# A decoder layer on eight cores: one bias load waited for apart, TensorE run ahead of its first work, and the first queries fetched between two sets of stores

**Profiler page.** The page is one execution under the profiler, slowest core; times in us unless marked ns, Lnnn a source line. Parts: engine busy times, 40 slices in busy tenths (PEclk is TensorE's granted clock), DMA queues, the critical chain, the costliest instruction groups (busy, mean ns, idle before and its releaser), DMA issues. The chain is left out here.

```text
span 473.7 us, 11277 instructions; the slowest of 8 cores (460.1 to 473.7 us)
## 1 busy us (share of the span) xinstructions
PE 407.7 (86%) x4287; PEld 281.6 (59%) x4287; DVE 304.9 (64%) x778; ACT 261.0 (55%) x565; POOL 128.4 (27%) x186
## 2 busy tenths in 40 slices
PE   1294487978999996999999999999976969889897
PEld 1283143545666764666666666766665935476797
DVE  2573054766667774667786766887211899987782
ACT  3132575876767764777887767863005224654740
POOL 3000122132222222222232321330004824562440
PEclk9998555599999997999999999999985989999999
DMA  7998899899999989999899998893872000000002
GB/s 184 261 332 289 241 273 300 277 304 325 290 291 315 305 253 301 281 247 312 268 303 319 314 293 270 283 315 108 254 239 68 0 1 0 1 2 1 0 1 89
DMA packets 49702, 100.77 MB, mean 213 GB/s; under 512 B 7472, under 2 KB 19888, under 8 KB 49392
## 3 DMA queue, kind: packets, MB, share of 16 engines
q1 hardware_dynamic: 39632, 67.80, 42.4%
q0 software_dynamic: 10016, 32.25, 25.4%
HBM read 53.89 MB, written 45.88 MB: 211 GB/s over the span
## 5 line engine op out<-in xcount | busy, mean ns | idle before, releaser
L630 POOL DMA_DIRECT2D bias<-offset_scratch x128 | 68.8, 538 | 245.3 <-DMA offset_scratch<-offs 214.0
L653 DVE CUSTOM_DVE_ANT_0 bias<-ap_s,bias 128x512 f32<-128x512 f32 x128 | 87.9, 687 | 69.8 <-issue 61.9
L729 ACT ACTIVATE bias<-bias,a_low 128x512 f32<-128x512 f32 x128 | 92.4, 722 | 23.5 <-DVE a_low L653 22.8
L780 PE MATMUL ap_r<-table,q_st 64*128 64x320 f32 (+2 forms) x192 | 72.3, 429 | 25.4 <-DMA q_st<-q_scratch 10.7
L800 PE MATMUL ap_t<-identity,bias 128*128 128x128 f32 x512 | 91.7, 306 | 0.4 <-DVE a_probs_t L665 0.4
L665 DVE COPY a_probs_t<-ap_t 128x512 f32<-128x512 f32 x128 | 88.2, 689 | 5.7 <-PE ap_t L800 5.6
L856 PEld LDWEIGHTS ap_rel<-a_probs_t,rel_w 128*64 128x64 f32 x1792 | 62.4, 138 | 33.7 <-issue 31.1
L856 PE MATMUL ap_rel<-a_probs_t,rel_w 128*64 128x64 f32 x1792 | 78.5, 230 | 0.4 <-DVE a_picked L684 0.4
L800 PEld LDWEIGHTS ap_t<-identity,bias 128*128 128x128 f32 x512 | 58.6, 150 | 31.3 <-issue 22.6
L791 PE MATMUL ap_s<-k_st,q_st 64*128 64x512 f32 x128 | 69.1, 540 | 1.9 <-DVE a_low L653 1.9
L714 ACT ACTIVATE offs<-ap_r 128x640 f32<-128x640 f32 x64 | 45.0, 703 | 36.7 <-PE ap_r L780 27.6
(11 more groups left out here) (143 smaller groups left out, 550.1 us busy)
## 6 DMA issues: line engine op xcount, KB each, us to landing
offset_scratch<-offs SPq DMA_DIRECT2D x96, 320.0 KB, 5.7
bias<-offset_scratch POOLq DMA_DIRECT2D x96, 256.0 KB, 5.8
offset_scratch<-offs SPq DMA_DIRECT2D x32, 256.0 KB, 6.0
bias<-offset_scratch POOLq DMA_DIRECT2D x32, 192.0 KB, 6.3
rel_w<-in_table_v SPq DMA_DIRECT2D x8, 640.0 KB, 13.4
q_st<-q_scratch SPq DMA_DIRECT2D x32, 128.0 KB, 6.9
k_st<-k_scratch SPq DMA_DIRECT2D x32, 128.0 KB, 6.1
probs_t<-in_w SPq DMA_DIRECT2D x2, 1024.0 KB, 12.1
```

The costliest lines, as they stand in the source:

```text
L630: pool.dma_start(bias[:, (STEPS * b + load) % BIAS_SLOTS, 0:moved(load // H)], bass.AP(offset_dram.tensor, offset_dram.offset + i * P * RW ...
L653: nc.vector.tensor_tensor_reduce(out=bias[:, place], in0=ps_s[:], in1=bias[:, place], scale=1.0, scalar=NEG, op0=ALU.add, op1=ALU.min, acc ...
L729: nc.scalar.activation(bias[:, place], bias[:, place], ACT.Exp, bias=low[:, place:place + 1], scale=-1.0, accum_out=sums[:, lb, h:h + 1]). ...
L780: return nc.tensor.matmul(ps_r[:, part, 0:n], q_rows(r), table[row_half(h), at + part * n:at + (part + 1) * n], start=True, stop=True)
```

**Starting point.**

| | us |
|---|---|
| Time, median of 3 runs (range) | 481.16 (481.1 to 483.73) |
| The profiled execution: its own time | 475.38 |
| its span on the slowest core | 473.7 |
| spans of the eight cores | 460.1 to 473.7 |
| TensorE busy in the span | 407.7 (86%) |
| VectorE, ScalarE, GpSimd busy | 304.9, 261.0, 128.4 |
| First product of the projections (L360) starts | 20.46 |
| First store of batch 0's queries (L212) is issued | 28.91 |
| Last of the 8 pieces of relative values (640 KB each) is issued by | 17.5 |
| Median time from issue to landing of such a piece | 13.4 |
| Store of 256 KB of queries or keys, issue to landing | 3.9 to 4.3 |

**Computes.**

```python
def attn(x):    # 16 heads of 16, relative positions for keys and values
    Q, K, V = (split_heads(x @ W.T + b) for W, b in ((Wq, bq), (Wk, bk), (Wv, bv)))
    scores = einsum('bhld,bhrd->bhlr', Q, K) * scale
    scores = scores + einsum('bhld,lrd->bhlr', Q, relative_k[rel_pos])
    a = softmax(scores)
    out = einsum('bhlr,bhrd->bhld', a, V) + einsum('bhlr,lrd->bhld', a, relative_v[rel_pos])
    return join_heads(out) @ Wo.T + bo

# x: 16 x 512 x 256, float32
x = x + attn(layernorm(x))
x = x + cross_attn(layernorm(x), ctx, mask)      # 64 context rows
x = x + ffn(layernorm(x))                        # 256 -> 1024 -> 256, ternary weights, gelu
```

**Patch.** It gives the load of the values' bias a semaphore of its own, on which VectorE waits ahead of the values only. It puts 28 transposes of the identity ahead of TensorE's first work; their output is overwritten later. And SyncE waits for the stores of batch 0 and issues the first block's four query loads ahead of the stores of batch 1, where before it issued them after all stores.

```diff
+WARM_UP = 28
...
-        w_loaded, bias_loaded, table_loaded, rel_loaded = sem("w_loaded"), sem("bias_loaded"), sem("table_loaded"), sem("rel_loaded")
+        w_loaded, bias_loaded, bias_v_loaded = sem("w_loaded"), sem("bias_loaded"), sem("bias_v_loaded")
+        table_loaded, rel_loaded = sem("table_loaded"), sem("rel_loaded")
...
-            sp.dma_start(bias_v[:], io["L0_attn_bv"].rearrange("(a n) -> a n", a=1).partition_broadcast(P)).then_inc(bias_loaded, 16)
+            sp.dma_start(bias_v[:], io["L0_attn_bv"].rearrange("(a n) -> a n", a=1).partition_broadcast(P)).then_inc(bias_v_loaded, 16)
...
                         for half in range(2):
                             to = q_dram[b, half, :, part] if t == 0 else k_dram[b, half, part]
                             sp.dma_start(to, src[:, b, KC * t + half].bitcast(F32)).then_inc(stored[b], 16)
+                if b == 0:
+                    sp.wait_ge(stored[0], STORES)
+                    for k in range(4):
+                        load_queries(sp, turned, shared, q_dram, 0, 0, k)
             sp.wait_ge(last_loaded, 16)
             sp.wait_ge(rel_loaded, 16 * REL_PARTS)
-
-            sp.wait_ge(stored[0], STORES)
-            for k in range(4):
-                load_queries(sp, turned, shared, q_dram, 0, 0, k)
...
             def rest_of_weights():
-                dve.wait_ge(bias_loaded, 2 * 16)
+                dve.wait_ge(bias_loaded, 16)
...
             def keep_v(b):
                 dve.wait_ge(v_zeroed, 1)
+                dve.wait_ge(bias_v_loaded, 16)
...
             pe.wait_ge(ident_ready, 1)
+            for n in range(WARM_UP):
+                nc.tensor.transpose(ps_v[:, 0, 0, 0:P], identity[:], identity[:])
             turn(0)
```

**After the run.** Run time went up by 1.3%.

The changed kernel is slower: 486.41 us median against 482.03 us in the runs beside it, 16 executions of each. The ratio is 1.0129 (95% interval 1.0091 to 1.0168), about 6 us. The ratios in this document leave out executions in which the cores of one die ran slower at a lower granted clock, so they are not the quotients of the medians. The profiled execution took 479.74 us, its slowest core (core 1) 478.0 us; before it was 475.38 us and 473.7 us (core 3).

The account below looks back on a forecast made before the run. It took the start to be bound by data, later parts by TensorE and the attention biases' path through memory. A 2.2 us gain at the fourth slot, passed on, gave 481.2 - 2.2 = 479.0 us, between 473.5 and 484.5.

Parts of the forecast that it names:

- VectorE's wait of 8.7 us goes, the first stores come some 6.5 us earlier, and none of it is paid out: Before attention: VectorE's 8.7 us wait for an unused bias goes; batch 0's stores start 6.5 us earlier, without direct gain.
- The warm-up may speed the first projections: Before 8.6 us: transposes fill TensorE's idle time and may speed the first projections; no direct gain counted.
- The first queries are asked for near 36.5 us: After batch 0's stores, ending near 36 us: first query loads issued near 36.5 instead of 41.57 us.
- The barrier stays near 45 us, and the first product of attention comes near 45.5 instead of 48.0 us: Start of attention: batch 1's stores take SyncE about 5.5 us, barrier near 45, first offset product 45.5 instead of 48.0.
- Batch 1's stores end near 47 us, and the first offset store goes out near 50 us: Gate for keys and offsets: batch 1's stores end near 47 instead of 43 to 45; offset store near 50, against 49.44.
- The next slots follow 0.95 us apart, and the fourth is ahead by 1 to 3 us: First attention slots: offsets ready in advance, spacing 0.95 instead of 1.43 us; net gain 1 to 3 us at the fourth.
- The sum: Whole kernel: the gain at the fourth slot passes on to the end, 481.2 - 2.2 = 479.0 us.
- The danger named on the other side: Batch 1's stores finish at 50 us, keys and offsets 3 us later, longer half clock: 486 us; slower by over 1%: 0.14.

**Why the prediction was wrong.**

**The main cause.** The change has SyncE wait for all of batch 0's stores before it issues batch 1's. Everything that engine issues afterwards stands behind this wait: eight stores, whose data are ready before it ends (the last projection ran at 33 us on the slowest core), then the barrier of all engines, the keys and the offsets of the first slot. On the slowest core SyncE issued nothing from 29.2 to 38.7 us, and between 38 and 40 us the DMA engines moved 4 GB/s. In the mean of the cores the time between the two sets of stores, with the issuing of the queries in it, grew from 0.7 to 11.3 us, the keys were asked for 5.4 us later, and slot 0 began 4.5 us later (61.2 against 56.7 us; slot 0 is the first head that VectorE handles in attention); the kernel took 1.013 of the time. This move alone on the old kernel took 1.014 and 1.012. With the old kernel's queries fetched just as early, but by ScalarE, it took 1.001 (0.997 to 1.005). The whole change with the same queries fetched just as early by ScalarE, so that SyncE never pauses, took 1.001 (0.997 to 1.006), with slot 0 at 57.4 us. In both pairs nothing differs but who waits and issues, so SyncE's waiting and issuing at this place is shown to cost the time. What is not shown is that undoing it in any other way brings the time back: see what stays open, below.

**"VectorE's wait of 8.7 us goes, the first stores come some 6.5 us earlier, and none of it is paid out": right in kind, and in size on the slowest cores only.** There the wait fell to 0.8 us and batch 0's first store went out at 21.8 us instead of 28.9 us; ScalarE had a wait of 3.9 us for the key table. But the wait had been 0.7 to 8.7 us long over the cores of the old kernel, 4.4 in the mean, and in the mean the first store came 3.9 us earlier (25.8 to 21.9 us). With the split alone the kernel took 1.001 (0.997 to 1.006): the first store went out at 21.5 us, 4.3 us earlier, and the keys were asked for at 43.9 us, no earlier than the 43.3 before. The DMA engines were 99% and 97% busy from 10 to 30 us in the changed kernel, so that earlier stores, as it seems, only waited in the queue.

**"The warm-up may speed the first projections": it did not.** The first 12 products of 512 columns took 5.3 us before (20.46 to 25.74 us) and 5.3 us after (12.71 to 18.00 us) on the slowest cores. From the start of the first to the start of the twelfth it was 4.8 us before and 4.5 us after in the mean of the cores, but 4.5 us with the split alone too, which has no warm-up. The 28 transposes ran from 1.6 to 6.5 us, and the 8 transposes of batch 0 took 1.09 instead of 1.94 us from first to last. TensorE then idled 3.0 us for the turned inputs, and the granted clock was 0.50, the level of 1.2 GHz, when the projections began at 12.7 us. With the warm-up alone the kernel took 1.002 (0.998 to 1.005).

**"The first queries are asked for near 36.5 us": nearly right.** It was 37.4 us in the mean of the cores (39.4 before), 38.7 us on the slowest. The gain there was real, and worth nothing, for the next step failed.

**"The barrier stays near 45 us, and the first product of attention comes near 45.5 instead of 48.0 us": this step failed.** It came at 48.45 us on the slowest core, and at 46.9 instead of 45.7 us in the mean. TensorE no longer waited for the queries but for the barrier, which stands behind SyncE's stores of batch 1: the product started 0.9 us after the last of these was issued, on all eight cores.

**"Batch 1's stores end near 47 us, and the first offset store goes out near 50 us": this is the term that was mis-sized.** The keys, which wait for those stores, were asked for at 48.7 us in the mean and 50.2 us on the slowest core; the first offset store went out at 51.8 us in the mean and 53.3 us on the slowest core. The prediction allowed 2 to 4 us for the queries and the pause together (an end near 47 instead of 43 to 45 us); the keys were asked for 5.4 us later in the mean. SyncE issued nothing for 9.4 us on the slowest core: before, the stores of batch 1 were issued while those of batch 0 were landing, and now the last of batch 0's had to land first. By estimate the DMA engines lost 3.4 us worth of bytes between 30 and 40 us, and issuing the queries took another 2.5 us ahead of batch 1's first store.

**"The next slots follow 0.95 us apart, and the fourth is ahead by 1 to 3 us": this step failed too.** The offset stores of the first slots were 1.2 us apart, against 1.43 us before. The fourth went out at 56.9 us against 53.7 us, on the two slowest cores: the lag of 3.9 us had shrunk to 3.2 us, and in the mean of the cores VectorE began the fourth slot 5.3 us later than before. A late start was not made up. The forecast's own terms gave less than it took, too: a first offset store 0.6 us later and three slots 0.48 us shorter make a gain of 0.9 us at the fourth slot, and 2.2 us were taken.

**What was read too hopefully.** The sum set the new start against 49.44 us, the first offset store of one core. That core was among the latest: the eight cores stood between 44.8 and 50.1 us, 47.2 in the mean. After the change all stood between 50.1 and 53.5 us. The danger named on the other side, stores of batch 1 that finish only at 50 us, keys and offsets 3 us late, and a time of 486 us, is what happened: the keys were 5 us late, and 486.4 us was measured, while the range ended at 484.5. Its third part, a longer half clock, is not shown to have cost anything.

**The clock.** TensorE had 11 us more of half clock between 30 and 150 us in the profiled execution after (67.4 against 56.3 us in the mean of the cores). The move alone showed 67.4 and 64.9 us, the split alone and the warm-up alone 64.0 and 63.6 us, and the last two took no more time. The 56.3 us are the lowest of all the profiled executions, and part of the 11 us is only TensorE idling through a later start. So the clock is not shown to be a cause. What part of the last 1 to 2 us (5.8 us at the end, 4.5 at slot 0) it has stays open.

**What stays open.** Split and warm-up together, with the queries at their old place, took 1.019 (1.009 to 1.030) and again 1.013 (1.005 to 1.021), though slot 0 began within 1.1 us of the old kernel. Each of them alone, and both with ScalarE fetching the queries, cost nothing measurable. So a pair of parts can cost something that neither does alone, and undoing only the move did not bring the old time back. The profiled executions don't tell why: behind slot 0 the mean core took 415.2 and 417.0 us in these two, 410.2 us before, but 417.5 us in the kernel with ScalarE fetching the queries, whose timed runs are level with the old kernel. The timed runs hint at the clock. In the executions that the ratios count, the mean granted clock was 0.899 and 0.898 in these two kernels and 0.904 with ScalarE fetching the queries; all three have the warm-up, so their records of the start compare. That is some 5 us more at half clock. Over the cores of one kernel 1 us more of it went with about 0.3 us more of span, so that by estimate the clock stands for 1.5 to 2 us of the 3.1 us by which the mean cores of the second of them and the ScalarE kernel differ (474.6 and 471.5 us). What moves the clock, and the rest of the difference, no run shows.

**What to carry to other kernels.**

Before a wait is put into the program of an engine that issues transfers, list all that this engine issues behind it, and ask what each of those feeds: here 0.5 MB was asked for 2 us earlier, and the keys and everything behind them came 4 to 5 us later. A barrier behind such a wait holds up all engines (the first product of attention came 1.1 us later). If a load must wait for stores while other stores are ready, let an engine that is idle there do the waiting; here that took away the loss and gained nothing over the old kernel (1.001). And when all cores count, read the row that carries the sum on all of them: the slowest core of one execution is not the typical one.

By the Trainium skill, page "DMA: Bandwidth & Descriptors", section "Two DMAs through the same engine are not ordered", a transfer that reads what another wrote has to be issued after a wait on the other's semaphore, on the same queue too. No run here left that wait out; the question was only which engine does it.

The same page, section "Issuing engines are not separate DMA queues", says that issuing from several engines saves issue time and gives no bandwidth. The runs agree: with ScalarE issuing the queries the DMA engines moved 338 GB/s from 30 to 40 us in the mean of the cores against 340 in the old kernel, and the time was 1.001 of the old one. What it saved was the wait of SyncE.

**What the runs showed of the hardware.**

The granted clock in the profile of the old kernel reads 1.00 from 20 to 26 us, yet the 512-column products there are 0.43 us apart, and 0.23 us apart from 27 us on:

```profile
24.46 1.05 PE L360 MATMUL pp_qk<-k_st,p_w_hi 128*128 128x512 f32 x2
25.32 0.63 PE L360 MATMUL pp_qk<-k_st,p_w_lo 128*128 128x512 f32 x1
...
27.35 0.40 PE L360 MATMUL pp_qk<-k_st,p_w_lo 128*128 128x512 f32 x1
27.59 0.63 PE L360 MATMUL pp_qk<-k_st,p_w_hi 128*128 128x512 f32 x2
```

In the changed kernel, where the warm-up came first, the same products run at the same pace (12 of them in 5.3 us in both kernels), and the row reads 0.50. Windows of the old kernel, then of the changed one:

```profile
24.00:26.00 2.00, 2.00 (x7) 1.47 (x6) 0.10 (x1) 0.00 (x0) 0.00 (x0) 1.00 0.95 325
```
```profile
14.00:16.00 2.00, 2.00 (x6) 1.52 (x6) 1.56 (x11) 0.30 (x1) 0.00 (x0) 0.50 0.98 208
```

So the first products ran at the pace of the lower level, although the old kernel's row says 1.00. The profiles of all kernels with the warm-up record 6 to 10 us of half clock in the first 30 us, in the mean of the cores, those of all kernels without it none. The mean clock of a core (0.920 before, 0.896 after, on the slowest) therefore partly compares two ways of recording the first 20 us. It is safer to read the clock off the spacing of products there.
